# An attention and mixture-of-experts block on one core: GpSimd's order in a beat, buffers for weight pieces and where the bias lies

## The chip, the cores and the metric

The kernel runs on one core of a Trainium2 chip. A core has TensorE (PE, with weight loads as a lane of their own, PEld), VectorE (DVE), ScalarE (ACT), GpSimd (POOL) and SyncE (SP), which issues most DMAs. Each engine works its own list of instructions in order; semaphores tie the lists together. The metric is device time in microseconds (us), the median of several runs.

## The reference

An image x of 192 channels and 128 x 128 pixels goes through two residual parts. Shapes, and what is left out, are in the comments.

```python
xn  = ln_over_channels(ln_over_channels(x)) * ln_w + ln_b
qkv = einsum('bchw,oc->bohw', xn, w_qkv)              # 1x1, 576 channels
qkv = depthwise_conv_3x3(qkv, w_dw)                    # SAME, one filter a channel
q, k, v = split(qkv * spatial_interaction, 3)          # 8 heads of 24 channels
attn = softmax(l2norm(q) @ l2norm(k).T * temperature)  # 24 x 24 a head, over pixels
x = x + einsum('bchw,oc->bohw', attn @ v, w_proj)

t  = tokens(x)                                         # 16384 tokens of 192
n  = ln_over_features(t)
p  = softmax(n @ gate_w + gate_b)                      # 4 experts
m  = p kept where it is one of the two largest, renormalised
h  = gelu(n @ w1[e] + b1[e])                           # 192 -> 768, each expert e
t  = t + sum_e m[e] * (h @ w2[e] + b2[e])              # 768 -> 192
```

All is float32. Products on PE are made of halves: a value is split into a rounded part ("hi") and the rest ("lo"), and three products hi*hi, lo*hi and hi*lo are summed.

## The kernel before, in words

**Stage one** runs over 32 steps of 4 image rows (512 pixels), with some steps ahead and behind, i from FIRST = -2 to LAST = 34. Each engine has a function of its own that is called with i and does the work of several neighbouring steps, so that they overlap. The steps from LO to HI run in a loop of two steps a turn, the others are written out. The path of one step: DVE takes each pixel's mean and variance (`bn_stats`, `mv`), GpSimd makes the inverse deviation `rs_all`, DVE normalises to `tn` (L622 to L627), ScalarE copies part of it beside itself (`tn_dup`, L538), PE transposes it (L744), ScalarE and DVE split it into `xh_a` (L491) and `xl_a` (L596), PE multiplies by w_qkv (L735) and ScalarE copies the result (`copy_z`). The 3 x 3 taps are shared out: PE does some as matmuls with diagonal matrices (L693), DVE the most (L589, function `tap`), GpSimd the last one (L411). In DVE's list the fourth statistic of step n+2 and its normalise stand between taps of step n.

Beside that, the experts' first weights are split in pieces. `PIECES_AT` says which of 16 pieces are done in which step: four each in steps 1, 2, 27 and 28. ScalarE makes the high half `wph` (L546), GpSimd the low half `wpl` (L447), SyncE stores both to the table `w1s_scratch` (`store_piece`, L332), in the step after. A piece n uses buffer n % 4, and ScalarE waits for that buffer's last store. ScalarE does its pieces ahead of the `xh_a` that follows. `LOAD_AT` says in which step raw weights are loaded.

**Stage two** multiplies v by the attention matrix in 64 units. SyncE loads `zr` (one DMA of four bands, L860) into one of three buffers and stores the result (L867); ScalarE and DVE split (L927, L965), PE multiplies (L1028), ScalarE evicts (L932).

**Stage three** runs in beats. The 32 steps of tokens are in groups of 8, 12, 8 and 4, and a batch is 4 steps. A step is projected in the beat that `proj_at` names, its inverse deviation made by GpSimd one beat after (`inverse_std`, L1356), it is normalised to `xn` two beats after (DVE L1471; `xn` has six slots), and after a batch's last step come gate, the two best experts and positions (`gate_at`; DVE makes `idx`, L1579). GpSimd then scatters the batch's tokens to `xs_scratch`, sorted by expert: 32 indirect DMAs a batch (L1336), either at once or eight in each of four beats. From beat 12 on each beat also computes one block of 512 sorted tokens through one expert, block J in beat 12 + J, 76 in all: PE L1749 (first weights, loaded by SyncE into `w1b`), ScalarE gelu with its bias (`hf` L1387, then `hh` L1390), DVE `hl` (L1719), PE L1767 and L1768. When a group's blocks are all stored, its steps are put together again one a beat (`comb_at`): GpSimd gathers both experts' rows of a step (8 indirect DMAs, L1349), in the iteration of its list before, and DVE weighs and adds them (L1677). `last_batch` = [1, 4, 6, 7] names the last batch of each group.

GpSimd's iteration n, before:

```python
gather(step of comb_at[n + 1])
for part in (1, 2, 3): scatter(batch of gate_at[n - 1 - part], part, 4)   # not batches 1, 4
inverse_std(step of proj_at[n - 1])
scatter(batch of gate_at[n - 1], 0, 1 if it is 1 or 4 else 4)
```

The iteration of batch 6 (its gate in beat 41) also has the gather of step 1, that of batch 7 (beat 64) the gather of step 9.

Of the kernel before, what the change touches and what calls it, by code (L numbers as in the profile page):

```python
# [23 lines left out]
C = 192  # L24
# [9 lines left out]
E = 4  # L34
# [21 lines left out]
W1C = 4 * 128  # L56
# [62 lines left out]
def build(nc, x, spat, ln_w, ln_b, w_qkv, w_dw, w_proj, temperature, gate_w, gate_b, w1, b1, w2, b2, out):  # L119
    top = ExitStack()  # L120
    with top:
# [20 lines left out]
        b1_col = sb(top, "b1_col", [128, E * CH])  # L142
# [24 lines left out]
        with p1:  # L167
# [7 lines left out]
            small = sb(p1, "small", [128, 6, ROWS])  # L175
            gw = sb(p1, "gw", [128, 2, E])
            gwc = sb(p1, "gwc", [128, 2, E])
            wph = sb(p1, "wph", [128, 4, PIECE], F32R)
            wpl = sb(p1, "wpl", [128, 4, PIECE], F32R)
# [33 lines left out]
            st_w = [sem(f"st_w{p}") for p in range(4)]  # L213
# [25 lines left out]
            FIRST, LAST, LO, HI = -2, NB + 2, 5, NB - 6  # L239
# [14 lines left out]
            pieces = [(wph[:, n % 4, :], wpl[:, n % 4, :], stage[:, n % (N_W1 // 2) * PIECE:(n % (N_W1 // 2) + 1) * PIECE]) for n in range(N_W1)]  # L254
            pieces += [(w2_hl[:, o:o + 3, 0:C], w2_hl[:, o:o + 3, C:2 * C], stage_w2[:, o % half:o % half + 3, :]) for o in range(0, NCH, 3)]
            PIECES_AT = {1: (0, 4), 2: (4, 8), NB - 5: (8, 12), NB - 4: (12, 16), NB - 2: (16, 20), NB: (20, 24)}
            LOAD_AT = {0: 0, 3: 1, NB - 3: 2, NB - 1: 3}
# [14 lines left out]
            def _(sp):  # L272
# [33 lines left out]
                with nc.allow_non_contiguous_dma(reason="24 columns of biases, once"):  # L306
                    load_w(b1_col[:, :], b1.rearrange("e (m p) -> p (e m)", p=128))
                assert n_w[0] == N_LD_W, n_w
                sp.wait_ge(const, 7)
# [16 lines left out]
                def store_piece(n):  # L326
# [4 lines left out]
                    for buf, o in ((wph, 0), (wpl, 128)):  # L331
                        sp.dma_start(w1s_dram[e, :, 3 * h:3 * h + 3, at + o:at + o + 128],  # L332
                                     buf[:, n % 4, :].bitcast(FP32).rearrange("p (m n) -> p m n", m=3)).then_inc(st_w[n % 4], 16)

                def step(i):
# [20 lines left out]
                    for n, g in pieces_of(i - 1):  # L356
# [11 lines left out]
                for p in range(4):  # L368
                    sp.wait_ge(st_w[p], 8 * N_W1)
# [82 lines left out]
            def _(act):  # L452
# [34 lines left out]
                def step(i):  # L487
# [45 lines left out]
                    if i.within(0, NB - 1):  # L533
                        for ct in range(4):
                            copy_z(i, ct)
# [3 lines left out]
                    if i.within(0, NB - 1):  # L539
                        copy_z(i, 4)  # L540
                    for n, g in pieces_of(i):
                        act.wait_ge(ld_e, 32 * (g + 1))
                        if n < N_W1:
                            wait(act, st_w[n % 4], 32 * (n // 4))
# [24 lines left out]
            def _(dve):  # L569
# [23 lines left out]
                def step(i):  # L593
# [16 lines left out]
                    b, a = i + 2, i + 1  # L610
# [5 lines left out]
                    for t in range(ROWS):  # L616
# [4 lines left out]
                        if t == ROWS - 1 and a.within(0, NB - 1):  # L621
                            wait(dve, ac_t, 2 * a.val)  # L622
                            dve.wait_ge(r_ok, 2 * a.val + 2)
                            for u in range(ROWS):
                                last = nc.vector.tensor_scalar(tn[:, u, 0:C], xtok[:, a.par, u, 0:C], mv[:, a.par, u, 0:1],
                                                               rs_all[:, bass.ds(a.val * ROWS + u, 1)], ALU.subtract, ALU.mult)
                            last.then_inc(tn_ok, 1)  # L627
# [192 lines left out]
        with pv:  # L820
# [31 lines left out]
            def _(sp):  # L852
                def load(u):
# [3 lines left out]
                    base = rows[4 * s * MV:4 * s * MV + KV, :]  # L857
                    (row, _), (col, _) = base.ap
                    bands = bass.AP(tensor=base.tensor, offset=base.offset, ap=[[row, KV], [row * MV, 4], [col, W]])
                    sp.dma_start(zr[:, u % 3, :, 1:W + 1], bands).then_inc(ld_z[u % 3], 16)  # L860
# [57 lines left out]
            def _(act):  # L918
# [5 lines left out]
                def z_split(u):  # L924
                    act.wait_ge(ld_z[u % 3], 16 * (u // 3) + 16)
# [150 lines left out]
        with p2:  # L1076
# [228 lines left out]
            def _(pool):  # L1305
# [54 lines left out]
                for n in range(n_beats):  # L1360
                    s = at(comb_at, n + 1)
                    if s is not None:
                        gather(s)
                    for part in (1, 2, 3):
                        b = at(gate_at, n - 1 - part)
                        if b is not None and b not in last_batch[:2]:
                            scatter(b, part, 4)
                    s = at(proj_at, n - LN_D)
                    if s is not None:
# [503 lines left out]
```

## Time and profile before

| | |
|---|---|
| median of 3 runs | 2482.39 us (2480.38 to 2482.44) |
| profiled execution, its own time | 2480.38 us |
| its span in the profile | 2478.6 us |
| PE busy | 2095.3 us, 85% of the span |
| DVE, ACT, POOL busy | 1535.2, 1233.2, 1059.1 us |
| DMA moved | 410.82 MB, mean 166 GB/s |

The span is cut by the program into stage one (0 to 745 us), stage two (745 to 946), the first projections (946 to 1094), the beats with blocks (1094 to 2423) and the end. A line of the trace reads: start, duration, engine, line, operation, output <- inputs, shapes, count; in square brackets the idle time ahead of it on its engine and what ended it.

### The profile page before, as it was taken

To read this page: it belongs to the slowest core of one execution; us is meant where nothing else is said; L and a number is where in the kernel's file an instruction comes from. 1 tells how busy PE (TensorE), PEld (TensorE's weight loads), DVE (VectorE), ACT (ScalarE), POOL (GpSimd) and SP (SyncE) were. 2 spreads that over 40 slices of the span, in tenths; PEclk is the share of its full clock that TensorE was granted. 3 is DMA by queue.
4 is the path that set the end of the run, shared out by engine and by line. 5 is a ranking of instruction groups with operands and counts; after the bars stand their busy time and mean duration, and the time that the engine had idled before them with its cause. 6 is when DMAs were issued, how large, how long until landed. Compare 5 with 4: busy or idle time off the path is not lost.

```text
span 2478.6 us, 37518 instructions
## 1 busy us (share of the span) xinstructions
PE 2095.3 (85%) x10924; PEld 1693.3 (68%) x10924; DVE 1535.2 (62%) x3350; ACT 1233.2 (50%) x2152; POOL 1059.1 (43%) x1154
## 2 busy tenths in 40 slices
PE   6788888888766786139999999999999999999992
PEld 3455555555543455129988889888888998898991
DVE  5688988898782334516766646675544666565652
ACT  3455555556443441014554545555555565566661
POOL 3556555665664321640065410277400036742424
PEclk9899999999887997559999999999999999999995
DMA  4242222222314566446676666669655658776753
GB/s 121 73 122 70 70 70 70 73 71 73 90 57 109 155 161 183 150 167 203 210 249 204 239 201 200 201 231 319 214 168 179 195 188 297 246 254 204 247 186 108
DMA packets 297499, 410.82 MB, mean 166 GB/s; under 512 B 27642, under 2 KB 228602, under 8 KB 297340
## 3 DMA queue, kind: packets, MB, share of 16 engines
q1 hardware_dynamic: 272764, 350.13, 44.9%
q0 software_dynamic: 24576, 58.75, 7.3%
q8 instruction: 77, 1.26, 0.2%
q14 instruction: 82, 0.67, 0.1%
HBM read 265.73 MB, written 143.07 MB: 165 GB/s over the span
## 4 chain that ended last, share of the span: by engine, by line
PE 43%; POOL 10%; issue 4%; DMA 2%; DVE 2%; ACT 0%; SPq 0%; POOLq 0%; ACTq 0%; DVEq 0%
PE bank L1749 18%; PE bank L1767 11%; POOL xs_scratch L1336 7%; PE bank L1768 5%; POOL yg L1349 4%; PE bank L1800 4%; PE bank L1792 3%; PE bank L1773 2%; DMA xs_scratch<-xn,idx 1%; DMA yg<-y_scratch,ydx 0%; PE bank L1818 0%; PE bank L1821 0%; DVE fin L1677 0%; DVE x L1448 0%; DVE hl L1719 0%
## 5 line engine op out<-in xcount | busy, mean ns | idle before, releaser
L1767 PE MATMUL bank<-w_hl,hh 128*128 x1824 | 552.7, 356 | 25.5 <-DVE hl L1719 21.9
L1719 DVE TENSOR_TENSOR hl<-hf,hh 128x512 fp32r<-128x512 f32 x456 | 314.3, 690 | 385.0 <-ACT hh L1390 384.2
L1387 ACT ACTIVATE hf<-bank,b_col 128x512 f32<-128x512 f32 x456 | 314.3, 689 | 465.7 <-PE bank L1749 465.5
L1768 PE MATMUL bank<-w_hl,hl 128*128 x1824 | 460.4, 252 | 0.0
L589 DVE SCALAR_TENSOR_TENSOR acc<-zwin,wdw,acc 128x512 f32<-128x512 f32 (+2 forms) x462 | 423.6, 935 | 6.5
L1767 PEld LDWEIGHTS bank<-w_hl,hh 128*128 128x128 f32 x1824 | 345.4, 189 | 51.6 <-issue 30.4
L1768 PEld LDWEIGHTS bank<-w_hl,hl 128*128 128x128 f32 x1824 | 350.3, 192 | 21.2
L1349 POOL DMA_INDIRECT yg<-y_scratch,ydx x256 | 257.9, 1007 | 223.2 <-DMA y_scratch<-yo 77.3
L1336 POOL DMA_INDIRECT xs_scratch<-xn,idx x256 | 258.4, 1010 | 131.5 <-issue 75.9
L1749 PE MATMUL bank<-p2xh_a,w1b 128*128 128x512 f32 x912 | 308.3, 419 | 4.2 <-DVE p2x_c L1713 2.1
L1390 ACT ACTIVATE hh<-hf 128x512 fp32r<-128x512 f32 x456 | 287.9, 631 | 14.5
L1749 PE MATMUL bank<-p2x_c,w1b 128*128 128x512 f32 x912 | 289.8, 399 | 0.0
L1356 POOL TENSOR_TENSOR rstd<-mv,pw 128x4 f32<-128x4 f32 x32 | 7.0, 220 | 602.8 <-DVE mv L1462 602.7
L411 POOL TENSOR_TENSOR last_tap<-acc,last_tap 128x512 f32<-128x512 f32 (+2 forms) x99 | 135.2, 1365 | 250.6 <-DVE acc L589 248.5
L693 PE MATMUL bank<-zwin,diag 128*128 128x512 f32 (+2 forms) x462 | 213.2, 603 | 8.5 <-issue 8.5
L1749 PEld LDWEIGHTS bank<-p2x_c,w1b 128*128 128x128 f32 x912 | 173.3, 190 | 41.2
L1749 PE MATMUL bank<-p2xl_a,w1b 128*128 128x512 f32 x456 | 182.5, 400 | 0.0
L1663 DVE TENSOR_REDUCE yo<-bank 128x192 f32<-128x384 f32 x304 | 148.3, 551 | 34.3 <-PE bank L1768 34.1
L693 PEld LDWEIGHTS bank<-zwin,diag 128*128 128x128 f32 x462 | 87.2, 203 | 89.0 <-issue 87.5
L414 POOL TENSOR_TENSOR qs<-last_tap,s_bc 128x512 f32<-128x512 f32 (+2 forms) x99 | 144.0, 1455 | 7.8
L1749 PEld LDWEIGHTS bank<-p2xh_a,w1b 128*128 128x128 f32 x912 | 140.1, 192 | 6.2 <-ACT hf L1387 3.3
L1792 PE MATMUL bank<-ident,xs 128*128 128x128 f32 x608 | 85.7, 285 | 64.1 <-DMA xs<-xs_scratch 64.1
(252 smaller groups left out, 3484.4 us busy)
## 6 DMA issues: line engine op xcount, KB each, us to landing
w1b<-w1s_scratch SPq DMA_DIRECT2D x152, 768.0 KB, 4.7
xs<-xs_scratch SPq DMA_DIRECT2D x76, 512.0 KB, 5.5
y_scratch<-yo SPq DMA_DIRECT2D x76, 384.0 KB
zr<-v_scratch SPq DMA_DIRECT2D x64, 240.0 KB, 3.3
xtok_scratch<-xtok SPq DMA_DIRECT2D x32, 384.0 KB, 2.6
v_scratch<-zv SPq DMA_DIRECT2D x64, 192.0 KB
vc_scratch<-cv SPq DMA_DIRECT2D x64, 192.0 KB, 2.5
vd<-vc_scratch SPq DMA_DIRECT2D x64, 192.0 KB
```

The lines of the kernel that those rows point to most:

```text
L589: nc.vector.scalar_tensor_tensor(out=a, in0=zwin[n.par][:, ct, ky + lo:ky + hi, kx:kx + W], scalar=wdw[:, ct, DVE_TAPS[ct][k]:DVE_TAPS[ct] ...
L693: last = nc.tensor.matmul(db[(n.par + ct) % 2][:, lo * W:hi * W].rearrange("p (r w) -> p r w", w=W), diag[:, ct, k, :], zwin[n.par][:, ct, ...
L1336: nc.gpsimd.indirect_dma_start(xs_dram, bass.IndirectOffsetOnAxis(ap=idx[:, h, b * NT + t:b * NT + t + 1], axis=0), src, None).then_inc(st ...
L1349: nc.gpsimd.indirect_dma_start(yg[:, s % 2, h, t, :], None, y_dram[g], bass.IndirectOffsetOnAxis(ap=ydx[:, h, s * ROWS + t:s * ROWS + t + ...
L1387: nc.scalar.activation(hf[:, k % 3, :], lb[k % 2][:, :], ACT.Gelu, bias=b1_col[:, bass.ds(exp_of[J] * CH + k, 1)]).then_inc(gelu, 1)
L1390: nc.scalar.activation(hh[:, k % 3, :], hf[:, k % 3, :], ACT.Copy).then_inc(hh_ok, 1)
L1663: nc.vector.tensor_reduce(out=yo[:, J % 2, t, :], in_=yb[t][:, 0:2 * C].rearrange("p (h c) -> p c h", h=2), axis=AX, op=ALU.add).then_inc( ...
L1719: nc.vector.tensor_tensor(hl[:, k % 3, :], hf[:, k % 3, :], hh[:, k % 3, :].bitcast(FP32), ALU.subtract).then_inc(hl_ok, 1)
L1749: last = nc.tensor.matmul(lb[k % 2][:, :], w[:, q, :], v[:, J % 2, :], start=(i == 0), stop=(i == 4))
L1767: nc.tensor.matmul(yb[t][:, 0:2 * C], hh[:, k % 3, cols], w, start=(k == 0), stop=False, skip_group_check=True)
L1768: last = nc.tensor.matmul(yb[t][:, 0:C], hl[:, k % 3, cols], w[:, 0:C], start=False, stop=(k == CH - 1), skip_group_check=True)
L1792: last = nc.tensor.transpose(mb[h][:, t * 128:t * 128 + 128], xs[:, J % 2, t, h * 128:h * 128 + 128], ident[:, :])
```

## The change

The bias b1 becomes column 512 of the weight table (written once by four DMAs, loaded with the weights), so that ScalarE no longer reads the expert's number from memory for each block. The pieces have two buffers instead of four, and SyncE stores a piece in its own step. The loop of stage one starts at 3, and two loads of raw weights come a step sooner. DVE normalises `tn(i+1)` ahead of the third tap; ScalarE copies it after two `copy_z`. `zr` is loaded by four DMAs, one a band. GpSimd's iteration has a new order (inverse, parts 0 to 3, a whole batch, and the gather last), and batches 6 and 7 are scattered at once, as 1 and 4 were. PE waits for GpSimd's constants at the start of stage three.

```diff
...
-W1C = 4 * 128
+W1C = 4 * 128 + 1
...
-b1_col = sb(top, "b1_col", [128, E * CH])
...
+    b1_col = sb(p1, "b1_col", [128, E, CH])
-    wph = sb(p1, "wph", [128, 4, PIECE], F32R)
-    wpl = sb(p1, "wpl", [128, 4, PIECE], F32R)
+    wph = sb(p1, "wph", [128, 2, PIECE], F32R)
+    wpl = sb(p1, "wpl", [128, 2, PIECE], F32R)
...
-    st_w = [sem(f"st_w{p}") for p in range(4)]
+    st_w = [sem("st_w0"), sem("st_w1")]
+    st_b1 = sem("st_b1")
...
-    FIRST, LAST, LO, HI = -2, NB + 2, 5, NB - 6
+    FIRST, LAST, LO, HI = -2, NB + 2, 3, NB - 6
     def slots(n):
...
-    pieces = [(wph[:, n % 4, :], wpl[:, n % 4, :], stage[:, n % (N_W1 // 2) * PIECE:(n % (N_W1 // 2) + 1) * PIECE]) for n in range(N_W1)]
+    pieces = [(wph[:, n % 2, :], wpl[:, n % 2, :], stage[:, n % (N_W1 // 2) * PIECE:(n % (N_W1 // 2) + 1) * PIECE]) for n in range(N_W1)]
-    LOAD_AT = {0: 0, 3: 1, NB - 3: 2, NB - 1: 3}
+    LOAD_AT = {0: 0, 2: 1, NB - 4: 2, NB - 2: 3}
     def pieces_of(i):
...
-            load_w(b1_col[:, :], b1.rearrange("e (m p) -> p (e m)", p=128))
+            load_w(b1_col[:, :, :].rearrange("p e m -> p (e m)"), b1.rearrange("e (m p) -> p (e m)", p=128))
+        sp.wait_ge(ld_w, 16 * N_LD_W)
+        with nc.allow_non_contiguous_dma(reason="24 columns of biases, once"):
+            for e in range(E):
+                sp.dma_start(w1s_dram[e, :, :, 512], b1_col[:, e, :]).then_inc(st_b1, 16)
...
-                             buf[:, n % 4, :].bitcast(FP32).rearrange("p (m n) -> p m n", m=3)).then_inc(st_w[n % 4], 16)
+                             buf[:, n % 2, :].bitcast(FP32).rearrange("p (m n) -> p m n", m=3)).then_inc(st_w[n % 2], 16)
         def step(i):
...
-            for n, g in pieces_of(i - 1):
+            for n, g in pieces_of(i):
...
-        for p in range(4):
-            sp.wait_ge(st_w[p], 8 * N_W1)
+        sp.wait_ge(st_b1, 16 * E)
+        for p in (0, 1):
+            sp.wait_ge(st_w[p], 16 * N_W1)
     def _(pool):
...
-                for ct in range(4):
+                for ct in range(2):
                     copy_z(i, ct)
-                copy_z(i, 4)
+                for ct in range(2, 5):
+                    copy_z(i, ct)
-                    wait(act, st_w[n % 4], 32 * (n // 4))
+                    wait(act, st_w[n % 2], 32 * (n // 2))
...
                         tap(n, 0, k + HEAD_START)
                     tap(n, 1, k)
-            b, a = i + 2, i + 1
+            b = i + 1
+            if b.within(0, NB - 1):
+                wait(dve, ac_t, 2 * b.val)
+                dve.wait_ge(r_ok, 2 * b.val + 2)
+                for t in range(ROWS):
+                    last = nc.vector.tensor_scalar(tn[:, t, 0:C], xtok[:, b.par, t, 0:C], mv[:, b.par, t, 0:1],
+                                                   rs_all[:, bass.ds(b.val * ROWS + t, 1)], ALU.subtract, ALU.mult)
+                last.then_inc(tn_ok, 1)
+            b = i + 2
                 tap(n, 2, 0)
...
                     last = nc.vector.bn_stats(stat[:, b.par, t, :], xtok[:, b.par, t, 0:C])
-                if t == ROWS - 1 and a.within(0, NB - 1):
-                    wait(dve, ac_t, 2 * a.val)
-                    dve.wait_ge(r_ok, 2 * a.val + 2)
-                    for u in range(ROWS):
-                        last = nc.vector.tensor_scalar(tn[:, u, 0:C], xtok[:, a.par, u, 0:C], mv[:, a.par, u, 0:1],
-                                                       rs_all[:, bass.ds(a.val * ROWS + u, 1)], ALU.subtract, ALU.mult)
-                    last.then_inc(tn_ok, 1)
                     tap(n, 2, t + 1)
...
-            base = rows[4 * s * MV:4 * s * MV + KV, :]
-            (row, _), (col, _) = base.ap
-            bands = bass.AP(tensor=base.tensor, offset=base.offset, ap=[[row, KV], [row * MV, 4], [col, W]])
-            sp.dma_start(zr[:, u % 3, :, 1:W + 1], bands).then_inc(ld_z[u % 3], 16)
+            for b in range(4):
+                r0 = (4 * s + b) * RV * CV
+                sp.dma_start(zr[:, u % 3, b, 1:W + 1], rows[r0:r0 + KV, :]).then_inc(ld_z[u % 3], 16)
         def store(u):
...
         def z_split(u):
-            act.wait_ge(ld_z[u % 3], 16 * (u // 3) + 16)
+            act.wait_ge(ld_z[u % 3], 64 * (u // 3) + 64)
...
         for n in range(n_beats):
+            s = at(proj_at, n - LN_D)
+            if s is not None:
+                inverse_std(s)
+            for part in range(4):
+                b = at(gate_at, n - 1 - part)
+                if b is not None and b not in last_batch:
+                    scatter(b, part, 4)
+            b = at(gate_at, n - 1)
+            if b in last_batch:
+                scatter(b, 0, 1)
-            for part in (1, 2, 3):
-                b = at(gate_at, n - 1 - part)
-                if b is not None and b not in last_batch[:2]:
-                    scatter(b, part, 4)
-            s = at(proj_at, n - LN_D)
-            if s is not None:
-                inverse_std(s)
-            b = at(gate_at, n - 1)
-            if b is not None:
-                scatter(b, 0, 1 if b in last_batch[:2] else 4)
     def _(act):
-        exp_of = {}
-
         def chunk(J, k):
-            if k == 0:
-                g = group_of_block[J]
-                act.wait_ge(tb_ok, g + 1)
-                exp_of[J] = act.value_load(tab[0:1, g, 1, J - B0[g]:J - B0[g] + 1], min_val=0, max_val=E - 1)
-            nc.scalar.activation(hf[:, k % 3, :], lb[k % 2][:, :], ACT.Gelu, bias=b1_col[:, bass.ds(exp_of[J] * CH + k, 1)]).then_inc(gelu, 1)
+            nc.scalar.activation(hf[:, k % 3, :], lb[k % 2][:, :], ACT.Gelu, bias=w1b[:, J % 2, k, 512:513].bitcast(FP32)).then_inc(gelu, 1)
...
         def prefix(b, fresh):
-            if b == 0:
-                pe.wait_ge(c2, N_C2)
...
+        pe.wait_ge(c2, N_C2)
         for n in range(n_beats):
```

## Rows read from the trace of the kernel before

**Rows 1.** Busy time by stage: window, PE, PEld, DVE, ACT, POOL (instructions), granted PE clock, DMA.

```profile
101.00:594.00 493.00, 429.35 (x1980) 283.15 (x1981) 442.07 (x768) 285.56 (x577) 289.44 (x304) 0.97 0.26 76
745.00:946.00 201.00, 150.47 (x588) 92.50 (x587) 63.55 (x95) 84.24 (x151) 67.29 (x87) 0.94 0.54 141
1094.00:2423.00 1329.00, 1292.89 (x7469) 1160.07 (x7470) 787.82 (x1886) 739.14 (x1163) 453.52 (x464) 0.98 0.67 220
```

**Rows 2.** Waits, 101 to 594: who waited for whom, total us, times, longest.

```profile
PE bank L744 <- ACT tn L538: 62.0, 24, 2.7
...
DVE acc L589 <- PE bank L693: 33.9, 47, 2.6
...
DVE xl_a L596 <- ACT xh_a L491: 24.9, 24, 13.3
```

**Rows 3.** Time lines of ACT, POOL, SP, ACT and DVE around the pieces.

```profile
65.02 0.58 ACT L491 ACTIVATE xh_a<-bank 128x512 fp32r<-128x512 f32 x1
...
69.78 5.76 POOL L447 TENSOR_TENSOR wpl<-stage,wph 128x384 fp32r<-128x384 f32 x4
...
92.95 0.62 SPq L332 DMA_DIRECT2D w1s_scratch<-wpl  x1
...
96.42 0.52 ACT L546 ACTIVATE wph<-stage 128x384 fp32r<-128x384 f32 x1 [9.18 <-DMA w1s_scratch<-wpl]
...
101.15 0.69 DVE L596 TENSOR_TENSOR xl_a<-bank,xh_a 128x512 fp32r<-128x512 f32 x1 [13.35 <-ACT xh_a L491]
```

**Rows 4.** DMA issues of the page: count, size of each, median us to landing.

```profile
zr<-v_scratch SPq DMA_DIRECT2D x64, 240.0 KB, 3.3
...
stage<-in_L_conv_w_qkv_dram SPq DMA_DIRECT2D x2, 72.0 KB, 2.0
```

**Rows 5.** SP's time line in stage two, one buffer's turn apart.

```profile
801.59 0.48 SPq L860 DMA_DIRECT2D zr<-v_scratch  x1
...
809.73 0.48 SPq L860 DMA_DIRECT2D zr<-v_scratch  x1
```

**Rows 6.** Time lines of PE and POOL at the start of stage three.

```profile
951.17 5.65 PE L1800 MATMUL bank<-mt,vd 96*128 96x200 f32 x16 [7.15 <-DMA vd<-u_scratch]
...
952.66 0.10 POOL L1325 MEMSET dcon<- 128x1 f32 x1
```

**Rows 7.** Time lines of POOL and DVE around the first scatters.

```profile
1016.87 0.96 POOL L1336 DMA_INDIRECT xs_scratch<-xn,idx  x1 [0.30 <-issue]
...
1020.70 0.28 DVE L1462 BATCH_NORM_AGGREGATE mv<-stat 128x2 f32<-128x6 f32 x3
...
1026.70 0.21 POOL L1356 TENSOR_TENSOR rstd<-mv,pw 128x4 f32<-128x4 f32 x1
```

**Rows 8.** Time lines of POOL and DVE in beat 20.

```profile
1252.32 1.30 POOL L1336 DMA_INDIRECT xs_scratch<-xn,idx  x1 [0.30 <-issue]
...
1259.65 1.25 DVE L1471 TENSOR_SCALAR xn<-x,mv,rstd 128x192 f32<-128x192 f32 x4 [6.87 <-DMA xs_scratch<-xn,idx]
...
1265.06 0.55 POOL L1356 TENSOR_TENSOR rstd<-mv,pw 128x4 f32<-128x4 f32 x1 [1.20 <-DVE mv L1462]
```

**Rows 9.** Time lines of POOL and DVE around the scatters of batches 4 and 6.

```profile
1391.14 0.95 POOL L1336 DMA_INDIRECT xs_scratch<-xn,idx  x1 [25.30 <-DVE idx L1579]
...
1431.63 0.96 POOL L1336 DMA_INDIRECT xs_scratch<-xn,idx  x1 [0.30 <-issue]
...
1659.59 0.94 POOL L1349 DMA_INDIRECT yg<-y_scratch,ydx  x1 [0.30 <-issue]
1664.64 1.00 POOL L1336 DMA_INDIRECT xs_scratch<-xn,idx  x1 [4.11 <-DVE idx L1579]
...
1674.07 1.07 DVE L1677 SCALAR_TENSOR_TENSOR fin<-yg,gwt,fin 128x192 f32<-128x192 f32 x3
...
1734.68 1.08 DVE L1677 SCALAR_TENSOR_TENSOR fin<-yg,gwt,fin 128x192 f32<-128x192 f32 x3 [8.94 <-DMA yg<-y_scratch,ydx]
```

**Rows 10.** Waits, 1664 to 1692.

```profile
ACT fin_a L1403 <- DMA out_dram<-fin_b: 3.9, 1, 3.9
```

## The prediction

> **What bounds the kernel now.** I read the profile's page first (the share of busy time and its 40 slices), then the engines' busy time by stage, then the waits of each stage, and then, where the change touches something, the time lines of single engines. The page's average (PE busy for 85% of the span) hides three stages with different limits, and each part of the change falls into one of them.
>
> Stage one, the convolution (until 745), is bounded by VectorE: in its loop of 24 steps, 101 to 594, DVE is busy 442 of 493 us and ScalarE and GpSimd 286 and 289 [rows 1]. A step takes 493/24 = 20.54 us. The waits say what holds DVE up: 33.9 us for the depthwise matmuls (L589 behind L693) and 24.9 for `xh_a`, 13.3 of it in one wait at the very edge of the window [rows 2, 3]. So DVE idles 33.9 + 24.9 − 13.3 = 45.5 us in 24 steps, 1.9 a step. Behind it stands one chain: PE's transposes wait 62.0 us for `tn` [rows 2], since DVE normalises `tn` late in a step.
>
> Stage two, attention times v (745 to 946), is bounded by nothing for long: PE is busy 150 of 201 us [rows 1], and the load of `zr` takes part in its cycle.
>
> Stage three, projections and experts in beats, is bounded by PE: 1293 of 1329 us [rows 1], 76 blocks, 17.5 us each. Whatever stops DVE or ScalarE there stops PE, because PE's second matmuls take `hh` and `hl` from them. GpSimd is busy a third of that time, but it works its queue in order: what stands ahead of a gather or a scatter decides when it runs.
>
> **The change, part by part.**
>
> *DVE's order.* `tn(i+1)` is computed before the third tap instead of behind the fourth statistic, about 8 instructions sooner, and ScalarE copies it after two `copy_z` and not four. No instruction is added. The transposes then follow PE's last z matmuls at once, the depthwise products stand ready when DVE asks, and both waits of DVE go. That is worth at most the 45.5 us of rows 2, and what GpSimd delivers for it (`rs_all`) is ready earlier in a step, so nothing new is late. I take all of it, 45 us, and 6 more for the steps outside the loop at the same 1.9 (three steps): −51. Bounds: nothing, when another wait takes over, to −58.
>
> *Longer loop.* LO 5 to 3 only makes two more steps go through the loop instead of straight code; the same work in the same order, costed at 0.
>
> *Two buffers for the weight pieces instead of four.* Today four pieces are split in each of steps 1, 2, 27 and 28. In step 1 all four buffers are free, ScalarE goes straight on to `xh_a` at 65.02; GpSimd makes the low halves from 69.78 on, 5.76/4 = 1.4 us each; in step 2 the buffers are busy, SyncE stores them only at 92.95, late in its list, ScalarE waits 9.18 us for that to land at 96.42, 3.5 us after the issue, and DVE stands 13.35 behind it [rows 3]. Step 28 repeats step 2, so the stall is there twice. With two buffers, pieces 3 and 4 of *every* such step wait for the store of pieces 1 and 2 of the same step: the first low half made by about 71.2, its store issued half a microsecond later and landed 3.5 after that, at 75.2; the second pair's other half 1.5 later, and then `xh_a` at about 77 instead of 65.02: +12 for step 1 and the like for 27. In steps 2 and 28 the store is no longer a step late, but the second pair waits as well: −2.6 to 0 each (say −1.5). Behind the waiting ScalarE stand `xh_a`, DVE and so the whole step. Two times 12 less two times 1.5 and 1 for rounding: +22, bounds +10 to +30. Stage one in sum −29.
>
> *b1 in the weight table.* Four DMAs of 768 single words, once, at the beginning behind the constants' loads; PE does not need the third x tile till 20 us later, so they lie beside the setup. ScalarE's register load per block goes; ScalarE is busy 739 of 1329 us there [rows 1]. Rows of 513 words make each load of weights 12 bytes longer in 6144, a beat ahead of its use. All 0; bounds −5 to +5.
>
> *The zr load in four.* One load of 240 KB lands in 3.3 us, one of 72 KB in 2.0 [rows 4]. A buffer's turn lasts 8.14 us (801.59 to 809.73, one issue costs SyncE 0.48 [rows 5]), holds one landing, and comes 64/3 = 21 times. The fourth DMA leaves 3 × 0.48 = 1.4 later and lands 2.0 to 3.3 after that: 3.4 to 4.7 instead of 3.3, +0.1 to +1.4 a turn, +3 to +30. The size is nearest to the row of 72 KB, so I take +3.
>
> The Trainium skill, page "DMA: Bandwidth & Descriptors", section "Anatomy of one DMA — SWDGE (gpsimd) path", says of DMAs issued by GpSimd that each pays about 2.0 us however small it is, and bytes/436e3 on top. By it the whole load would take an estimated 2.6 us (the trace has 3.3) and a quarter 2.1, so the split would cost 0.9 a turn, and the term would be +19 and not +3.
>
> *PE's wait for the constants,* moved ahead of the projections: the first runs at 951.17, GpSimd's last constant is written at 952.66 [rows 6]. 1.5 us later, of which the next projection's wait for its own load takes most: +0.4.
>
> *GpSimd's order in a beat.* Three effects.
> (a) The first batches. Today scatters of batch 0 part 1 begin at 1016.87 while the eighth step's variance is ready only at 1020.98; its inverse comes behind them at 1026.70 [rows 7]. With the inverse first GpSimd idles from 1016.6 to 1021 and all later scatters, which run back to back till the first block, shift: +4.7.
> (b) Batches 2, 3 and 5, scattered in four parts while the beats run. `xn` has six slots; DVE's normalise waits for the part of six steps ago. Today part 0 ends at 1253.6, DVE is released at 1259.65 after 6.87 us of waiting, some 6 us behind the last issue; part 1 runs *right behind* part 0, ahead of the inverse at 1265.06 [rows 8], and so is early for the next beat. After the change each part stands behind the inverse of its own beat, ends 7 to 10 us into the next beat and lands 6 later, when DVE has been waiting for some 5 us again. That makes losses in beats that have none today, by the same reckoning 4.9, 3.1, 6.4 and 7.5 us in the four beats 21, 22, 23 and 25, in sum +22 (bounds +10 to +32), and one of +7.4 for batch 5.
> (c) Batches 6 and 7 are no longer cut into parts: all 32 scatters stand ahead of the gather. A like run of 32 takes 1391.14 to 1432.6, 41.5 us. Batch 6's indices come at 1664.64; today the gather for step 1 is over by then (1660.5), and DVE uses it at 1674.07 [rows 9]. After: scatters until 1706.1, eight gathers at the same pace until 1716.4, landing 3.5 later (between the 2.0 of rows 4 and the 6 of rows 8): 1719.9, so DVE stands 46 us, with PE behind it. Of that, 1 goes unnoticed (6.87 of waiting cost 6 in the beat of rows 8), and 3.9 are lost there today to ScalarE's wait for the output's store [rows 10]. Today's parts push later gathers back, with a wait of 8.94 at 1734.68 [rows 9]; that goes, −8. So 46 − 1 − 3.9 − 8 = +33. The same order stands once more, batch 7 with the gather of step 9: +33 again (bounds 25 to 40 each). Nobody needs those scatters early: the blocks that read them come at least 11 beats later in the plan.
>
> Sum: −51 + 22 + 3 + 0.4 + 4.7 + 22 + 7.4 + 33 + 33 = +75. Against the profiled execution's own 2480.4 (span 2478.6): 2555. The median of the runs is 2 above that execution, within what one run differs from the next; I predict 2556.
>
> **Rivals.**
> *GpSimd's order costs nothing* (the other side). If the gathers of steps 1 and 9 were not held up by the scatters ahead of them and the parts still landed in time, (a) to (c) fall away, 2555 − 100 = 2455. It turns on one point: whether the first gather behind batch 6 starts before DVE gets to its product (1674.07). Against it: one engine, in order, and 41.5 us of scatters. Only far shorter scatters would do it.
> *The new order in stage one gains nothing,* since DVE then waits for something else (GpSimd's `rs_all`, the z matmuls): 2555 + 51 = 2606. For it: the 1.9 us a step are small beside a step of 20.5, and PE is busy 429 of 493 us there [rows 1]. Against it: all of DVE's waits hang on one chain.
> *The new waits are shorter than reckoned:* the landings nearer 2 us than 6, (b) at +10, (c) at 25 each, pieces at +10: 2510 to 2525.
> *The pitch of 513 words slows weight loads or their DMAs in the beats.* PE has no slack there; 0.3 us a block would be +23, 2580; 1 us a block +76, 2630. Against it: no row with such a pitch; the loads are a beat early.
> *No change,* gains and losses cancelling, needs 75 us of error with one sign.
>
> **How the numbers follow.** Forecast 0.70; shorter waits 0.09; stage one gains nothing 0.08; pitch 0.05; GpSimd's order free 0.06; cancelling 0.02. The low end takes pieces at +10, (b) at +10 and (c) at 25 each (−40) with part of them at a time: 2510. The high end takes in the rival without the gain in stage one: 2606. A difference under 0.2% (5 us) could not be told from none. Faster 0.07, same 0.03, slower 0.90.
>
> **What the profile after would show.** DVE's `tn` ahead of the third tap, no wait of PE for `tn`, steps of 18.7 us; ScalarE's waits for `w1s_scratch` in four steps, DVE idle 11 to 14 us in each; SyncE with four issues per `zr`, first use 3.4 us behind the first issue; a gap of 4 us on GpSimd ahead of the eighth inverse; DVE waiting for scatters in about six beats more; two waits of DVE for `yg` of some 46 us, with 32 scatters ahead of that gather. I'd be wrong if DVE's step stays at 20.5, or if those two waits are short.

## The result and the profile after

The changed kernel takes 2630.11 us, median of 4 runs (2625.04 to 2637.29), against 2482.34 before: a ratio of 1.060, 95% interval 1.0574 to 1.0625. Slower, as forecast, but by 148 us and not by 74, and above the range (2510 to 2606). The profiled execution has a span of 2627.1, 148.5 more than before.

Where the 148.5 went, stage by stage, read from the starts of marker instructions in both time lines (the last `xl_a` of stage one, the first projection, the first and the last block's first `hf`):

| from ... to | before | after | difference | forecast |
|---|---|---|---|---|
| start to last `xl_a` of stage one | 691.7 | 735.7 | +44.0 | −29 |
| to the first projection (stage two) | 259.5 | 268.9 | +9.4 | +3.4 |
| to the first block | 150.8 | 156.6 | +5.9 | +4.7 |
| the blocks | 1305.8 | 1394.8 | +88.9 | +95.4 |
| to the end | 70.8 | 71.1 | +0.3 | 0 |

Stage one misses its forecast by 73 us. Behind it the errors of +6.0, +1.2 and −6.5 cancel, so the whole miss is as large as that of stage one, and the rows say where it lies.

VectorE's groups in 16 steps of the loop, 160 to 480 us, by shape; first before, then after (count, busy us, mean ns, idle ahead and its releaser):

```profile
L589 DVE SCALAR_TENSOR_TENSOR acc<-zwin,wdw,acc 128x512 f32<-128x512 f32 x219 | 200.5, 934 | 2.8
L589 DVE SCALAR_TENSOR_TENSOR acc<-zwin,wdw,bank 128x512 f32<-128x512 f32 x47 | 35.1, 746 | 20.9 <-PE bank L693 20.9
...
L625 DVE TENSOR_SCALAR tn<-xtok,mv,rs_all 128x192 f32<-128x192 f32 x64 | 19.6, 366 | 0.0
```

```profile
L596 DVE SCALAR_TENSOR_TENSOR acc<-zwin,wdw,acc 128x512 f32<-128x512 f32 x217 | 174.0, 819 | 2.7
L622 DVE TENSOR_SCALAR tn<-xtok,mv,rs_all 128x192 f32<-128x192 f32 x64 | 70.2, 1155 | 0.0
L596 DVE SCALAR_TENSOR_TENSOR acc<-zwin,wdw,bank 128x512 f32<-128x512 f32 x47 | 34.8, 741 | 7.3 <-PE bank L701 7.0
```

The waits did shrink (20.9 to 7.0 for PE, and none left for `xh_a` in the loop, against [rows 2]). PE's wait for `tn` is gone too; in its place PE waits for a copy of ScalarE's:

```profile
PE bank L743 <- ACT zwin L474: 27.1, 16, 2.0
```

But the same 64 instructions that make `tn` take 1155 ns each instead of 366. What stands beside them is seen in the two time lines of one step after, VectorE's line and then GpSimd's:

```profile
403.88 5.34 DVE L622 TENSOR_SCALAR tn<-xtok,mv,rs_all 128x192 f32<-128x192 f32 x4
```

```profile
403.64 1.48 POOL L417 TENSOR_TENSOR last_tap<-acc,last_tap 128x512 f32<-128x512 f32 x1 [0.40 <-PE bank L717]
405.20 1.28 POOL L420 TENSOR_TENSOR qs<-last_tap,s_bc 128x512 f32<-128x512 f32 x1
406.44 1.32 POOL L417 TENSOR_TENSOR last_tap<-acc,last_tap 128x512 f32<-128x512 f32 x1
407.84 1.27 POOL L420 TENSOR_TENSOR qs<-last_tap,s_bc 128x512 f32<-128x512 f32 x1
```

Four operations of GpSimd end at 409.1 and four of VectorE at 409.2: each normalise lasts about as long as the GpSimd operation that it meets.

The DMA issues of the page after (count, KB each, median us to landing), answering to [rows 4] and, for `w1s_scratch`, to the 3.5 us of [rows 3]:

```profile
zr<-v_scratch SPq DMA_DIRECT2D x256, 60.0 KB, 1.9
w1s_scratch<-wph SPq DMA_DIRECT2D x16, 192.0 KB, 5.9
w1s_scratch<-wpl SPq DMA_DIRECT2D x16, 192.0 KB, 6.5
w1s_scratch<-b_col SPq DMA_DIRECT2D x4, 3.0 KB, 20.3
```

Four stores of 3 KB take 20 us at the median (11 to 26). At the beginning PE waits for the x tile that is loaded behind them, and ScalarE waits for the pieces' stores in each of the four steps (steps 1 and 2 shown, 27 and 28 are alike). PE, then ScalarE, after:

```profile
46.42 0.48 PE L772 MATMUL bank<-ident,xc_a 128*128 128x128 f32 x1 [14.56 <-DMA xc_b<-in_x_dram]
```

```profile
88.48 0.52 ACT L553 ACTIVATE wph<-stage 128x384 fp32r<-128x384 f32 x1 [14.29 <-DMA w1s_scratch<-wpl]
...
125.64 0.52 ACT L553 ACTIVATE wph<-stage 128x384 fp32r<-128x384 f32 x1 [14.96 <-DMA w1s_scratch<-wpl]
```

In the beats the forecast's picture stands. GpSimd after, batch 6: the first of 32 scatters, the last, the first and the last issue of the gather behind them; then VectorE's two long waits, for batch 6 and batch 7, answering to [rows 9]:

```profile
1751.09 1.00 POOL L1343 DMA_INDIRECT xs_scratch<-xn,idx  x1 [10.91 <-DVE idx L1580]
...
1790.89 0.96 POOL L1343 DMA_INDIRECT xs_scratch<-xn,idx  x1 [0.30 <-issue]
1792.16 0.98 POOL L1356 DMA_INDIRECT yg<-y_scratch,ydx  x1 [0.30 <-issue]
...
1800.97 0.95 POOL L1356 DMA_INDIRECT yg<-y_scratch,ydx  x1 [0.30 <-issue]
```

```profile
1803.59 1.08 DVE L1678 SCALAR_TENSOR_TENSOR fin<-yg,gwt,fin 128x192 f32<-128x192 f32 x3 [42.97 <-DMA yg<-y_scratch,ydx]
...
2220.60 1.08 DVE L1678 SCALAR_TENSOR_TENSOR fin<-yg,gwt,fin 128x192 f32<-128x192 f32 x3 [43.17 <-DMA yg<-y_scratch,ydx]
```

The gather of step 1 is through at 1801.9 and VectorE goes on 1.7 us later: a wait of 43 us, where 46 was forecast. The beats with these waits last 58.5 and 59.6 us (20.2 and 20.8 before).

### The profile page after: what moved, and what is told of

The parts are those of the page before. It is cut to its first block, busy times and chain, and to the rows that moved or that the text cites. A ratio compares the mean times of both kernels' runs of the same rounds, so it can differ in the third digit from the quotient of the medians.

```text
span 2627.1 us, 37195 instructions
## 1 busy us (share of the span) xinstructions
PE 2123.9 (81%) x10924; PEld 1713.7 (65%) x10924; DVE 1570.9 (60%) x3350; ACT 1231.2 (47%) x2152; POOL 1065.1 (41%) x1154
## 4 chain that ended last, share of the span: by engine, by line
PE 41%; POOL 10%; issue 4%; DVE 4%; DMA 3%; ACT 0%; SPq 0%; POOLq 0%; DVEq 0%
PE bank L1750 17%; PE bank L1768 11%; POOL xs_scratch L1343 8%; PE bank L1769 5%; PE bank L1801 3%; PE bank L1793 2%; DMA xs_scratch<-xn,idx 2%; POOL yg L1356 2%; PE bank L1774 1%; DVE xn L1472 1%; PE bank L1817 1%; PE bank L1820 0%; DVE hl L1720 0%; DVE p2xl_a L1713 0%; DVE stat L1456 0%
## 5 line engine op out<-in xcount | busy, mean ns | idle before, releaser
L1768 PE MATMUL bank<-w_hl,hh 128*128 x1824 | 561.1, 362 | 109.6 <-DVE hl L1720 107.7
L1388 ACT ACTIVATE hf<-bank,w1b 128x512 f32<-128x512 f32 x456 | 314.2, 689 | 487.0 <-PE bank L1750 485.9
L596 DVE SCALAR_TENSOR_TENSOR acc<-zwin,wdw,acc 128x512 f32<-128x512 f32 (+2 forms) x462 | 374.8, 829 | 6.6
L1356 POOL DMA_INDIRECT yg<-y_scratch,ydx x256 | 251.6, 983 | 271.4 <-DVE fin L1678 120.0
L1678 DVE SCALAR_TENSOR_TENSOR fin<-yg,gwt,fin 128x192 f32<-128x192 f32 x256 | 91.6, 412 | 123.7 <-DMA yg<-y_scratch,ydx 123.7
```

The lines of the kernel that those rows point to most:

```text
L596: nc.vector.scalar_tensor_tensor(out=a, in0=zwin[n.par][:, ct, ky + lo:ky + hi, kx:kx + W], scalar=wdw[:, ct, DVE_TAPS[ct][k]:DVE_TAPS[ct] ...
L1356: nc.gpsimd.indirect_dma_start(yg[:, s % 2, h, t, :], None, y_dram[g], bass.IndirectOffsetOnAxis(ap=ydx[:, h, s * ROWS + t:s * ROWS + t + ...
L1388: nc.scalar.activation(hf[:, k % 3, :], lb[k % 2][:, :], ACT.Gelu, bias=w1b[:, J % 2, k, 512:513].bitcast(FP32)).then_inc(gelu, 1)
L1768: nc.tensor.matmul(yb[t][:, 0:2 * C], hh[:, k % 3, cols], w, start=(k == 0), stop=False, skip_group_check=True)
```

## The experiments

Two theories stood against each other for the missing gain of the early `tn`: VectorE and GpSimd hold each other up, or some other wait takes over. For the rest each part was run alone in the kernel before. Times are medians; the kernel before, run beside each of them, took 2481 to 2483.

**The early tn alone.** DVE's loop over `tn` stands ahead of `tap(n, 2, 0)`, and ScalarE copies after two `copy_z`; all else is as before.

```diff
-                        for ct in range(4):
+                        for ct in range(2):
                             copy_z(i, ct)
...
+                    if b.within(0, NB - 1):
...
+                        for t in range(ROWS):
+                            last = nc.vector.tensor_scalar(tn[:, t, 0:C], xtok[:, b.par, t, 0:C], mv[:, b.par, t, 0:1],
...
                         tap(n, 2, 0)
...
-                        if t == ROWS - 1 and a.within(0, NB - 1):
...
```

> The kernel before with one part of the change: VectorE normalises tn ahead of the third tap and ScalarE copies it after two copy_z. Theory (VectorE and GpSimd hold each other up on SBUF): in the new place tn falls on GpSimd's last tap and product, so each of its four instructions takes about 1.1 us instead of 0.37; the steps of the loop stay at 20.5 us and the time at 2482, within 10. Rival (the prediction's own step, nothing is given back): tn stays at 0.37 us, steps of 18.7 us, 2431.

Measured: 2479.03, ratio 0.9984 (0.9968 to 1.0000). A step (mean of 20, from `xl_a` to `xl_a`) is 20.52 us against 20.50. VectorE's rows, 160 to 480:

```profile
L590 DVE SCALAR_TENSOR_TENSOR acc<-zwin,wdw,acc 128x512 f32<-128x512 f32 x220 | 177.6, 826 | 2.8
L616 DVE TENSOR_SCALAR tn<-xtok,mv,rs_all 128x192 f32<-128x192 f32 x60 | 65.9, 1158 | 0.0
```

The forecast's −51 is not there, with no other part of the change in the kernel. VectorE is busy 308 of these 320 us and PE 289, so it is VectorE, with its longer instructions, that sets the step.

**GpSimd's long operations shrunk, without and with the early tn.** The last tap and its product are done for 4 of 128 columns; the rest of `qs` is left zero, so that part of the output is left out.

```diff
-                            nc.gpsimd.tensor_tensor(last_tap[:, ct, lo:hi, :], acc[:, ct, lo:hi, :], last_tap[:, ct, lo:hi, :],
+                            nc.gpsimd.tensor_tensor(last_tap[:, ct, lo:hi, 0:4], acc[:, ct, lo:hi, 0:4], last_tap[:, ct, lo:hi, 0:4],
...
-                            nc.gpsimd.tensor_tensor(qs[:, n.par, ct, lo:hi, :], last_tap[:, ct, lo:hi, :],
-                                                    s_bc[:, n.par, lo:hi, :], ALU.mult).then_inc(qs_ok, 1)
+                            nc.gpsimd.tensor_tensor(qs[:, n.par, ct, lo:hi, 0:4], last_tap[:, ct, lo:hi, 0:4],
+                                                    s_bc[:, n.par, lo:hi, 0:4], ALU.mult).then_inc(qs_ok, 1)
```

> The kernel before, in which GpSimd's last tap and its product with the spatial interaction are done for 4 of the 128 columns only (the rest of qs is zero: that part of the output is left out). It is the base for the next run. Theory: VectorE's taps that today take 0.94 us fall to 0.73 to 0.75, since nothing of GpSimd's stands in their way, and DVE's busy time per step falls from 18.45 to about 16; the steps are then set by PE and the chain over tn, 19 to 20 us. Rival (taps have their own cause for the longer time): 0.94 stays.

> The last two together: tn early, and GpSimd's last tap and product for 4 of 128 columns only (that part of the output is left out). Theory: with GpSimd's long operations gone, tn in its new place takes 0.3 to 0.4 us an instruction, and the steps are 1 to 2 us shorter than with small GpSimd operations alone (25 to 45 us in sum). Rival (tn is slow in its place for another reason, or PE's z matmuls take over as the limit): tn at 1.1 us, or the same steps as in the run without the early tn.

Measured: 2429.43 without the early `tn` (ratio 0.9786, 0.9751 to 0.9820), 2369.29 with it (0.9543, 0.9515 to 0.9571), two runs each; steps of 19.23 and 17.31 us. VectorE's rows, 160 to 480, without and then with:

```profile
L592 DVE SCALAR_TENSOR_TENSOR acc<-zwin,wdw,acc 128x512 f32<-128x512 f32 x233 | 169.6, 745 | 2.9
L592 DVE SCALAR_TENSOR_TENSOR acc<-zwin,wdw,bank 128x512 f32<-128x512 f32 x49 | 36.5, 746 | 48.4 <-PE bank L696 48.4
...
L628 DVE TENSOR_SCALAR tn<-xtok,mv,rs_all 128x192 f32<-128x192 f32 x68 | 21.0, 375 | 0.0
```

```profile
L593 DVE SCALAR_TENSOR_TENSOR acc<-zwin,wdw,bank 128x512 f32<-128x512 f32 x56 | 41.8, 747 | 26.8 <-PE bank L698 26.8
...
L619 DVE TENSOR_SCALAR tn<-xtok,mv,rs_all 128x192 f32<-128x192 f32 x72 | 22.4, 375 | 0.0
```

With GpSimd's operations out of the way the early `tn` is worth 1.92 us a step and 60 us in all, and each normalise takes 375 ns in either place. Taps fall from 934 to 745 ns. So it is GpSimd's two operations that cost the gain, not a limit of PE: PE does a step in 17.3 us here, and 18.7 were forecast. That the 1.92 is the prediction's 1.9 a step is chance. With the taps shorter VectorE waits more to begin with (48.4 us for PE above), 26.8 of it stays, and the gain ends where PE is busy all of the time, 320 of 320 us.

**The bias column alone.** Table rows of 513 words, four stores of single words at the beginning, no register load on ScalarE.

```diff
-W1C = 4 * 128
+W1C = 4 * 128 + 1
...
+                    for e in range(E):
+                        sp.dma_start(w1s_dram[e, :, :, 512], b1_col[:, e, :]).then_inc(st_b1, 16)
```

> The kernel before with b1 as column 512 of the weight table, with its four stores of single words at the beginning, and without ScalarE's register load. Theory: the stores hold up the third load of x, PE waits for it some 10 to 14 us longer at the beginning, and nothing else changes: 2492 to 2496. Rival (the prediction's): the stores lie beside the setup and cost nothing, 2482; rival two: the pitch of 513 words slows the weight loads in the beats, 2500 and more, to be seen in beats longer than 15.47 us.

Measured: 2516.18, ratio 1.0148 (1.0114 to 1.0182): +34, more than either theory had. Not from the beats, which keep their 15.47 us: the first step is 24.8 us (12.9 before), steps 2 and 28, which wait for the pieces' stores, are 45.9 and 43.8 (35.5 and 34.2), and step 30, in which ScalarE waits 8.2 us for raw weights loaded behind the last of these stores, is 30.1 (21.7). Its DMA issues:

```profile
w1s_scratch<-wph SPq DMA_DIRECT2D x16, 192.0 KB, 9.3
w1s_scratch<-wpl SPq DMA_DIRECT2D x16, 192.0 KB, 11.6
w1s_scratch<-b_col SPq DMA_DIRECT2D x4, 3.0 KB, 20.5
```

**Rows of 576 words, and of 520.** The table in memory gets a wider pitch, and the load takes the first 513 words of a row; nothing else differs from the run just shown (`W1D` is 4 * 128 + 8 for 520).

```diff
+W1D = 4 * 128 + 64
-        w1s_dram = nc.dram_tensor("w1s_scratch", (E, 128, CH, W1C), FP32, kind="Internal").ap()
+        w1s_dram = nc.dram_tensor("w1s_scratch", (E, 128, CH, W1D), FP32, kind="Internal").ap()
```

> The kernel with the bias column, as before, but the table in memory has rows of 576 words (a multiple of 64) and not 513; the load takes the first 513 of each. Theory: what made the pieces' stores land after 9.3 and 11.6 us and not after 3.0 and 3.4 was that their rows of 512 bytes began at addresses that are multiples of 4 bytes only; now they land after 3 to 4 us again, and steps 2 and 28 go back from 45.9 and 43.8 us to 34 to 36. The 12 us at the beginning for the single words stay: 2490 to 2497. Rival (stores into the table are slow because of something else in the bias edit): landings of 9 us and more, 2510 to 2520.

> The kernel before with the bias column and rows of 520 words, a multiple of 32 bytes but not of 64, in memory. If addresses in multiples of 32 bytes are enough, the stores land after 3 to 4 us and the time is 2476 to 2484; if the rows must begin at multiples of 64 bytes or more, landings are 6 us and longer and the time is 2500 to 2516.

Measured: 2479.13, ratio 0.9985 (0.9971 to 0.9999), and 2477.02, ratio 0.9994 (0.9972 to 1.0016). DMA issues with 576, then with 520:

```profile
w1s_scratch<-wph SPq DMA_DIRECT2D x16, 192.0 KB, 3.1
w1s_scratch<-wpl SPq DMA_DIRECT2D x16, 192.0 KB, 3.3
w1s_scratch<-b_col SPq DMA_DIRECT2D x4, 3.0 KB, 3.6
```

```profile
w1s_scratch<-wph SPq DMA_DIRECT2D x16, 192.0 KB, 3.5
w1s_scratch<-wpl SPq DMA_DIRECT2D x16, 192.0 KB, 3.8
w1s_scratch<-b_col SPq DMA_DIRECT2D x4, 3.0 KB, 3.1
```

All of the bias column's 34 us goes, the 12 at the beginning too, which my expectation had put down to the single words. As many single words land in 3.1 to 3.6 us when the rows begin at multiples of 32 bytes, and in 20.5 when they begin at multiples of 4 bytes only.

**Two buffers alone.** `n % 4` becomes `n % 2`, and SyncE stores in the same step.

```diff
-                    for n, g in pieces_of(i - 1):
+                    for n, g in pieces_of(i):
...
-                            wait(act, st_w[n % 4], 32 * (n // 4))
+                            wait(act, st_w[n % 2], 32 * (n // 2))
```

> The kernel before with two buffers for the weight pieces, stored in their own step. Theory: in each of the four steps with pieces the third waits for the landing of the first's store, 14 to 15 us on ScalarE; against two such waits before that is 30 to 35 us more, 2512 to 2517. Rival (the prediction's +22): 2504.

Measured: 2495.81, ratio 1.0054 (1.0039 to 1.0069): +13. Four waits, but shorter than in the whole change, the first of them:

```profile
73.81 0.52 ACT L546 ACTIVATE wph<-stage 128x384 fp32r<-128x384 f32 x1 [9.10 <-DMA w1s_scratch<-wpl]
```

The four steps take 28.0, 32.0, 32.4 and 32.2 us (17.8, 35.5, 21.5 and 34.2 before). My theory of 30 to 35 was wrong; it had read the whole change's waits as those of two buffers.

**The whole change with rows of 576 words,** to see whether the stores also explain its longer waits:

> The whole change, with rows of 576 words in the table in memory instead of 513 and nothing else. Theory: the miss of the prediction is made of two things, tn (about 48 us of gain that did not come) and stores at addresses that are multiples of 4 bytes only (13 us at the beginning, 5 to 6 in each of the four steps with pieces); the second goes: 2630 - 33 to 38 = 2592 to 2597. Rival (the longer steps with pieces come from the early tn or the new places of the raw loads): 2612 or more.

Measured: 2586.71, ratio 1.0422 (1.0378 to 1.0465): 43 less than the changed kernel. The four steps go from 34.1, 37.3, 38.4 and 37.0 to 28.6, 32.8, 33.3 and 32.3, and the first from 26.4 to 13.9: 32 us in these five (30.4 in stage one as a whole), and 7 in beats 20 to 25, whose losses vary from execution to execution. The last `xl_a` of stage one is at 705.3 us, and at 705.6 with two buffers alone, so next to nothing is left in it for the parts that no run has alone, the longer loop and the earlier raw loads.

**GpSimd's order alone.** The order inverse, parts, whole batch, gather, and all else as before.

```diff
+                    s = at(proj_at, n - LN_D)
+                    if s is not None:
+                        inverse_std(s)
+                    for part in range(4):
+                        b = at(gate_at, n - 1 - part)
+                        if b is not None and b not in last_batch:
+                            scatter(b, part, 4)
+                    b = at(gate_at, n - 1)
+                    if b in last_batch:
+                        scatter(b, 0, 1)
                     s = at(comb_at, n + 1)
                     if s is not None:
                         gather(s)
...
```

> The kernel before with GpSimd's new order in a beat alone. Theory and prediction agree: +4.7 at the first scatters, +22 and +7 in the beats of batches 2, 3 and 5, twice +31 to +33 for the gathers behind batches 6 and 7: 2574 to 2582. Rival (part of that came from the other parts of the change, such as the longer weight rows): 2540 to 2560.

Measured: 2571.37, ratio 1.0346 (1.0317 to 1.0375): +89. The beats with the two long waits are 58.2 and 59.7 us. The loss comes without the other parts of the change.

**The zr load in four alone.**

```diff
-                    sp.dma_start(zr[:, u % 3, :, 1:W + 1], bands).then_inc(ld_z[u % 3], 16)
+                    for b in range(4):
+                        r0 = (4 * s + b) * RV * CV
+                        sp.dma_start(zr[:, u % 3, b, 1:W + 1], rows[r0:r0 + KV, :]).then_inc(ld_z[u % 3], 16)
```

> The kernel before with zr loaded by four DMAs a unit. Theory: the fourth issue leaves 1.4 us later, and the landing is no shorter by more than 1: +3 to +9, 2485 to 2491. Rival (each DMA pays a fixed 2 us, so a quarter lands almost as late as the whole): +19, 2501.

Measured: 2489.61, ratio 1.0024 (1.0007 to 1.0041): +7 (+2 to +10 by the interval), near the low end of the bounds (+3 to +30).

**Three ways to a faster kernel,** each of which undoes or shifts something read above: stores in their own step with four buffers; `tn` behind the second statistic instead of the fourth, with ScalarE copying it after three `copy_z` (there GpSimd is nearly done); batches 6 and 7 in eight parts of four, one a beat, behind the gather; and all three.

```diff
-                    for n, g in pieces_of(i - 1):
+                    for n, g in pieces_of(i):
...
-                        if t == ROWS - 1 and a.within(0, NB - 1):
+                        if t == 1 and a.within(0, NB - 1):
...
-                        scatter(b, 0, 1 if b in last_batch[:2] else 4)
+                        scatter(b, 0, 1 if b in last_batch[:2] else 8 if b in last_batch else 4)
```

> The kernel before, four buffers, with only the place of the stores changed: SyncE stores a piece in its own step and not in the next. Theory: the two waits of 13 us in the second step of each pair go, as the stores have landed by then: 2482 - 20 to 27 = 2455 to 2462. Rival (SyncE's next x load stands behind the stores and comes late, so PE waits): 2475 or more.

> The kernel before with tn two places earlier only, behind the second statistic and not the fourth, and ScalarE copying it after three copy_z. Theory: GpSimd's product ends at about that point, so tn takes 0.3 to 0.5 us an instruction and comes 1.5 us earlier, of which the chain to the transposes gives back 0.5 to 1.5 us a step: steps of 19.0 to 20.0 us, 2445 to 2470. Rival (GpSimd still overlaps, tn at 0.8 us or more): 2478 to 2484.

> The kernel before with batches 6 and 7 scattered in eight parts of four, one a beat, still behind the gather of the same iteration. Theory: a gather of 10.3 us and a part of 5.1 fit into a beat of 16.3, so the two waits of 8 to 9 us for yg and the two shorter ones behind them go: -15 to -20, 2462 to 2467. Rival (those waits come from the gathers themselves): 2480.

> The kernel before with stores of the pieces in their own step (four buffers), tn behind the second statistic, and batches 6 and 7 in eighths. Theory: the three gains lie in different places and add: 14 + 12 to 37 + 15 to 20, so 2410 to 2441. Rival (they share one wait): 2455 or more.

Measured: 2468.31 (ratio 0.9941, 0.9923 to 0.9958), 2459.41 (0.9896, 0.9873 to 0.9918), 2465.21 (0.9925, 0.9902 to 0.9948), and 2423.76 together (0.9759, 0.9742 to 0.9775), faster than both kernels; the three gains add up (14, 23 and 17; 58 together). The stores gave 14 and not 20: step 2 falls from 35.5 to 24.0 and not to 20.5, and the step behind it is 23.4 (19.7 before). Behind the second statistic `tn` still meets GpSimd's last product, 578 ns each:

```profile
L590 DVE SCALAR_TENSOR_TENSOR acc<-zwin,wdw,acc 128x512 f32<-128x512 f32 x229 | 188.1, 840 | 2.9
L590 DVE SCALAR_TENSOR_TENSOR acc<-zwin,wdw,bank 128x512 f32<-128x512 f32 x49 | 36.5, 746 | 27.3 <-PE bank L694 26.7
L626 DVE TENSOR_SCALAR tn<-xtok,mv,rs_all 128x192 f32<-128x192 f32 x64 | 33.3, 578 | 0.0
```

The steps are 19.78 us. So in this place `tn` costs VectorE 0.8 us a step more than in the old one (4 x 0.21), and the move is still worth 0.7 (20.50 − 19.78). Little of that comes from the waits, 26.7 us where there were 20.9 and 8.1; most comes from the taps, 840 ns instead of 934, which is 1.3 us a step for 14 of them.

## Why the prediction was right and wrong

**The early tn: the step that failed first.** The prediction said that no instruction was added and that both waits would go, "I take all of it". The waits went as it said; the mis-step was to take the moved instructions at their old duration. The prediction's own sign of being wrong, a step that stays at 20.5, came true. In 16 steps VectorE's waits shrank by 20.9 + 8.1 (that for `xh_a`) − 7.0 = 22 us, the 14 taps of a step that read two tiles of SBUF became shorter by 0.115 us each, 26 us, and the 64 normalises longer by 0.79 each, 51 us: nothing is left. The rival "gains nothing" was named, but with another cause (a wait for `rs_all` or for PE) and 8%.

The Trainium skill has this in the page "SBUF — State Buffer", section "SBUF: two separate sides": VectorE and GpSimd share one pair of ports, taken as a lock for a whole instruction by whichever starts first, a GpSimd operation or a VectorE operation in a two-port mode or (against a GpSimd operation that reads SBUF) with two SBUF inputs, and the other engine stands still. The trace agrees: 1155 ns a normalise beside GpSimd operations of 1.27 to 1.48 us, 375 without them. In which mode the normalise runs, no run shows. The profile of before had a sign of it: taps that add to `acc` took 934 ns, taps of the same size that add to a bank of PSUM 746.

**The bias column: 0 forecast, 34 measured alone.** The rival of the 513-word pitch was there, with the loads in the beats as its place. It was the stores, in stage one, and the start: the term "All 0; bounds −5 to +5" was mis-sized, since it had looked at bytes and not at where each row begins, and had put the four small stores beside the setup, where the load of x waits behind them. That 520 words cost nothing shows that it is the address, not the size; rows at multiples of 8 or 16 bytes were not run. That rival's 2630 at 1 us a block is the measured time by chance: with the column alone the blocks take 1299.0 us, and 1305.8 before.

The Trainium skill says in "Collectives: The Full Stack", section "Rules for kernel authors", that buffers aligned to 32 bytes avoid a read-modify-write in hardware. It is said of collectives; for plain stores the times agree, 3.1 to 3.8 us at multiples of 32 bytes against 9.3 to 20.5 at multiples of 4. Whether a read-modify-write is what takes the time, no run shows.

**Two buffers: right in kind.** Forecast +22, alone +13: the waits come in all four steps, ten us more in the two that had none, and 2 to 3.5 less in the two that had one. The forecast was too high for the two new ones by 1 to 2 us each, as it took 3.5 us for a landing, and the stores land here after 2.1 and 2.4. With the slow stores each of the four grew by another 5 us.

**zr:** +3 taken, +7 measured. A quarter lands in 1.9 us, its fourth issue leaves 1.4 later, 3.3 in sum as the whole load's 3.3. Where ScalarE waits for it, its use comes 3.52 us behind the first issue on average, 3.36 before: 0.16 in each of 21 turns, 3.4 in all, the size of the term. What the rest is stays open. The estimate worked out from the Trainium skill, +19, was further off.

**GpSimd's order: right in kind, each sum within a few us.** +4.7 forecast at the first scatters (+5.9 for that stretch, which took 150.6 to 155.3 us in the runs with the old order, so that its size is not settled); new losses in beats 20 to 25 of 20.0 (22 forecast) and in 39 to 41 of 8.0 (7.4); the two long waits 43 us instead of 46, and what they leave in sum, +29.8 and +31.2 (33 each). The wait is 3 shorter because the gather lands 1.7 us behind its last issue and not 3.5, and the scatters go a little faster. That the 20.0 is so near is in part luck: for beats 21, 22, 23 and 25 the forecast was 4.9, 3.1, 6.4 and 7.5, and they lost 0.6, 7.1, 2.5 and 7.7; with rows of 576 words beats 20 to 25 lost 12.9.

**In sum:** alone, the early `tn`, the bias column and the two buffers give −3, +34 and +13, together the 44 us that stage one lost. With the stores put right the changed kernel takes 2587, inside the range; the remaining 31 above 2556 are the gain that `tn` did not bring (48, the 51 less the 3 that it brought alone), less what other terms were too high. The low end of the range does not follow from its own terms: 2555 − 40 is 2515 and not 2510, which changes nothing in this account.

## What to carry to other kernels

Before moving an operation of VectorE, look at what GpSimd runs at its new time, not only at what it waits for; the duration of an instruction belongs to its place. When a table gets a column, keep its rows at multiples of 32 bytes (rows of 2080 and 2304 bytes cost nothing here, rows of 2052 cost 34 us). And in an engine's in-order list, put what someone waits for soon ahead of what is wanted late, in portions that fit the gap.

## What the hardware showed that I had not expected

Stores to memory whose rows begin at multiples of 4 bytes only: 768 single words land after 20.5 us, and a load of x issued behind them lands after 23 to 25 (at most 6.4 before), while the same at multiples of 32 bytes takes 3.1 to 3.6. Stores of 192 KB in rows of 512 bytes go from 3 to 9 or 12 us when eight are issued together, and from 2.1 and 2.4 to 5.9 and 6.5 when they are stored in their own step with two buffers. The loads from the same 513-word rows hardly differ (5.5 us, against 4.7 to 5.6 with rows of 512).
